# A graph network's kernel: tail products moved to the next span, list loads, buffer releases and zero fills moved

**Trace summary.** How to read it: one execution, slowest core, us unless ns; L and a number is a source line. 1 busy time by engine, 2 the same in 40 slices (tenths; PEclk the granted TensorE clock), 3 DMA queues, 4 the chain that set the end, 5 groups by cost and what they waited for, 6 DMA issues and landing times. The chain is left out here.

```text
span 5379.8 us, 152230 instructions
## 1 busy us (share of the span) xinstructions
PE 4535.3 (84%) x46690; PEld 3163.4 (59%) x46690; DVE 4347.7 (81%) x13787; ACT 2381.3 (44%) x6306; POOL 3234.5 (60%) x3352
## 2 busy tenths in 40 slices
PE   4588888888888888749995999989899995799995
PEld 2355555555555555427774777764677773577773
DVE  6588888888888888779996888865788886788886
ACT  6344444444444444544442444436444444444442
POOL 0477777777777777550001777761677773677771
PEclk9666666666666666557776999999999997999996
DMA  5544444444444444453334444444444445544446
GB/s 160 148 124 125 125 125 126 126 125 126 125 125 125 125 125 125 109 157 92 91 91 136 134 136 137 132 105 136 141 137 132 138 137 141 161 138 138 132 138 168
DMA packets 547982, 701.69 MB, mean 130 GB/s; under 512 B 216594, under 2 KB 431171, under 8 KB 547708
## 3 DMA queue, kind: packets, MB, share of 16 engines
q0 software_dynamic: 151440, 361.73, 25.9%
q1 hardware_dynamic: 396444, 338.77, 21.2%
HBM read 632.68 MB, written 67.40 MB: 130 GB/s over the span
## 5 line engine op out<-in xcount | busy, mean ns | idle before, releaser
L742 POOL DMA_INDIRECT at_kv<-kv_tab,at_idx x1568 | 1532.4, 977 | 482.1 <-issue 474.8
L2106 POOL DMA_INDIRECT ag_spill<-g_tab,ag_idx x1008 | 977.7, 970 | 830.4 <-DMA ag_idx<-spill_tab 529.1
L2291 ACT ACTIVATE ag_msg<-ag_pair 128x768 bf16<-128x768 f32 x1152 | 871.8, 808 | 1236.9 <-PE ag_pair L2221 1214.1
L2230 PE MATMUL ag_sum<-ag_hot,ag_msg 128*128 128x224 bf16 x10368 | 1095.7, 260 | 0.0
L2230 PEld LDWEIGHTS ag_sum<-ag_hot,ag_msg 128*128 128x128 bf16 x10368 | 950.5, 98 | 184.5 <-issue 183.5
L2143 DVE TENSOR_SCALAR ag_hot<-iota_win,ag_node 128x224 bf16<-128x224 bf16 x4032 | 832.4, 290 | 0.0
L2221 PE MATMUL ag_pair<-xs,ag_pick 128*32 128x384 bf16 x13824 | 675.9, 331 | 63.9 <-DVE ag_pick L2133 63.9
L2112 POOL DMA_INDIRECT ag_spill<-g_tab,ag_idx x576 | 556.0, 965 | 175.5 <-issue 163.3
L2160 DVE CAST ag_msg<-ag_pair 128x768 bf16<-128x768 f32 x576 | 547.6, 951 | 98.6 <-PE ag_pair L2221 96.5
L2221 PEld LDWEIGHTS ag_pair<-xs,ag_pick 128*32 128x32 bf16 x13824 | 319.9, 97 | 283.3 <-issue 84.7
L2133 DVE TENSOR_SCALAR ag_pick<-ag_pick,iota_p 128x1024 bf16<-128x1024 bf16 x432 | 223.4, 517 | 238.0 <-DMA ag_pick<-slot_tab 238.0
(11 more groups left out here) (336 smaller groups left out, 8223.1 us busy)
## 6 DMA issues: line engine op xcount, KB each, us to landing
ag_pick<-slot_tab SPq DMA_DIRECT2D x144, 768.0 KB
rk_hi_bc<-hi_tab SPq DMA_DIRECT2D x48, 832.0 KB
ag_spill<-g_tab,ag_idx POOLq DMA_INDIRECT x1584
at_attr<-attr SPq DMA_DIRECT2D x196, 128.0 KB, 2.6
at_qd<-q_tab SPq DMA_DIRECT2D x1568, 12.0 KB
at_kv<-kv_tab,at_idx POOLq DMA_INDIRECT x1568, 2.8
tr_dv<-dinv_tab SPq DMA_DIRECT2D x72, 256.0 KB
g_tab<-xs SPq DMA_DIRECT2D x48, 384.0 KB, 2.7
```

Of the source, the lines that this page charges most:

```text
L742: nc.gpsimd.indirect_dma_start(kv[:, s.slot, ch, :], None, env["kv_tab"], bass.IndirectOffsetOnAxis(ap=idx[:, s.slot, ch:ch + 1], axis=0)) ...
L2106: nc.gpsimd.indirect_dma_start(spill[:, k, o, :], None, table, bass.IndirectOffsetOnAxis(ap=idx[:, k, o:o + 1], axis=0)).then_inc(tail_in[ ...
L2230: last = nc.tensor.matmul(sum_ps[k][:, 0:WIN], row[:, part * DIM:(part + 1) * DIM], hot[:, k, ch, :], start=first and part == 0, stop=end ...
L2291: nc.scalar.activation(msg[:, p % (2 * GROUP), :, :], pair_ps[p % 3][:, :, 0:3 * DIM], ACT.Copy).then_inc(copied[p], 1)
```

**Old kernel.**

| what | before |
|---|---|
| runs | 5383.9, 5387.33, 5390.5 us |
| profiled execution | 5381.56 us, span 5379.8 us |
| busy share of the span | TensorE 84%, VectorE 81%, GpSimd 60%, ScalarE 44% |
| mean granted TensorE clock | 0.803 of full speed |
| attention's first and last q load | 196.0 and 2190.7 us |
| first gather of layer 0, last late gather of layer 2 | 2930.88 and 5296.12 us |

**Computes.**

```python
h = relu(layernorm(x))
q, k, v = h @ Wq.T, h @ Wk.T, h @ Wv.T                      # 8 heads of 16
scores = einsum('ehc,ehc->eh', q[dst], k[src]) / 4 + edge_attr @ We.T
x = x + segment_sum(v[src] * segment_softmax(scores, dst), dst)
h = relu(layernorm(x))
for W, b, g, beta in three_layers:                           # self loops added to src, dst
    msg = (h @ W)[src] * norm[:, None]
    h = batch_norm(relu(segment_sum(msg, dst) + b), g, beta) # no relu in the last
x = x + h
```

**Change tried.** The tail products of span s now run behind the spilled sums of s, a step later; the wait that protects the sum's buffer moves from them to the first `sums`, and `merge` waits for them too. The late path's zero fill moves ahead of the spans, and with it the release of the first late loads and gather; TensorE waits for the last merge instead. In layer 0 span 0's lists are loaded ahead of `xs`. In attention VectorE fills `qd` and `hot_w` instead of GpSimd, behind a first small table that no longer waits for the other constants; the load of `we` waits for its own fill alone, and the first loads of `qd` wait for its fill.

```diff
         q_in = [sem(f"q_in{k}") for k in range(2)]
+        q_zeroed, hot_zeroed = sem("q_zeroed"), sem("hot_zeroed")
         hot_widened, place_cast = sem("hot_widened"), sem("place_cast")
...
             "node_summed", "count_copied", "nodes_made", "scale_spread", "scaled", "placed", "added"))
-        MADE = 16
+        MADE = 14
         block = c.enter_context(nc.Block())
...
         def _(sp):
-            sp.wait_ge(made, 8)
+            sp.wait_ge(made, 1)
             for g in range(G):
...
                     s.freed(sp, q_spread, 2)
+                    if isinstance(s.n, int) and s.n == 0:
+                        sp.wait_ge(q_zeroed, 1)
                     alone(sp)
...
             nc.gpsimd.memset(we[:, :], 0.0).then_inc(made, 1)
-            nc.gpsimd.memset(qd[:, :, :, :, :], 0.0).then_inc(made, 1)
             nc.gpsimd.memset(sel_head[:, :, :], 0.0).then_inc(made, 1)
             nc.gpsimd.memset(sel_feat[:, :, :], 0.0).then_inc(made, 1)
-            nc.gpsimd.memset(hot_w[:, :, :], 0.0).then_inc(made, 1)
             nc.gpsimd.memset(scale_d[:, :], 1.0).then_inc(made, 1)
...
             nc.gpsimd.memset(turn[:, :], 0.0).then_inc(made, 1)
-            pool.wait_ge(made, 10)
+            pool.wait_ge(made, 8)
             for part in range(3):
-                pool.wait_ge(made, 10 + part)
+                pool.wait_ge(made, 8 + part)
                 nc.gpsimd.affine_select(out=sel_head[:, :, :].rearrange("p h (c w) -> p h c w", w=W),
...
         def _(dve):
-            dve.wait_ge(made, MADE)
             nc.vector.tensor_scalar(big_c[:, :, :], env["mask_c"][:, :].unsqueeze(1).to_broadcast([P, HEADS, C]), BIG,
                                     None, ALU.mult).then_inc(tables, 1)
+            nc.vector.memset(qd[:, :, :, :, :], 0.0).then_inc(q_zeroed, 1)
+            nc.vector.memset(hot_w[:, :, :], 0.0).then_inc(hot_zeroed, 1)
+            dve.wait_ge(made, MADE)
             b_sum, b_max = [None], [None]
...
             act.wait_ge(made, MADE)
+            act.wait_ge(hot_zeroed, 1)
             with passes(act, sh, env) as w:
...
         def _(sp):
-            if layer == 0:
+            def load_rows():
                 for p in range(PAIRS):
...
                 sp.dma_start(node[:, k, PLACE_C:PLACE_C + TAIL_C], env["rel_tab"][:, tail(s)]).then_inc(node_in[k], 16)
+                if layer == 0 and isinstance(s.n, int) and s.n == 0:
+                    load_rows()
 
...
                 dve.wait_ge(summed, s.nth)
+                dve.wait_ge(tail_summed, s.nth)
                 if not (isinstance(s.n, int) and s.n < 1):
...
 
+            nc.vector.memset(late_hot[:, :], 0.0).then_inc(late_done, 1)
             steps(dve, sh.SPANS, 2, [(1, copy(1)), (0, take(0)), (0, tail_part), (0, hot_part(0)), (1, copy(4)), (0, take(1)),
...
             dve.wait_ge(late_set, 2)
-            nc.vector.memset(late_hot[:, :], 0.0).then_inc(late_done, 1)
             with late_windows(dve) as w:
...
                     k = s.slot
+                    if p == 0 and not (isinstance(s.n, int) and s.n < 2):
+                        pe.wait_ge(added, 2 * s.nth - 4)
                     pe.wait_ge(copied[p], s.nth)
...
                 pe.wait_ge(tail_in[k], 16 * TAIL_C * s.use)
-                if not (isinstance(s.n, int) and s.n < 2):
-                    pe.wait_ge(added, 2 * s.nth - 4)
                 for o in range(TAIL_C):
...
                 else:
-                    order += [(1, sums(PAIRS - GROUP + i)) for i in range(GROUP)] + [(1, spilled), (0, tails)]
+                    order += [(1, sums(PAIRS - GROUP + i)) for i in range(GROUP)] + [(1, spilled), (1, tails)]
             steps(pe, sh.SPANS, 2, order)
+            pe.wait_ge(added, 2 * sh.SPANS)
             with late_windows(pe) as w:
```

**Predicted.** The prediction took GpSimd's gathers to set the pace. Gains of 33 (layer ends), 16 (late path), 14 (layer 0's lists) and 10 us (attention's start) sum to 73, near 5314 us; with 5 kept back 5319 us, range 5298 to 5350.

**Effect.** Run time stayed within half a per cent, up by 0.46%.

| what | before | after |
|---|---|---|
| runs on one chip | 5390.5 us median (5383.17 to 5398.31, 19) | 5423.47 us median (5391.79 to 5428.33, 19) |
| profiled execution | 5381.56 us, span 5379.8 us | 5425.44 us, span 5423.7 us |
| mean granted TensorE clock | 0.803 | 0.793 |
| attention: first gather, last gather | 198.6, 2207.6 us | 188.2, 2230.1 us |
| the three convolutions, from start to late addition | 735.0, 699.4, 698.3 us | 741.1, 706.3, 704.8 us |

The change is slower: the ratio after to before is 1.0046, with a 95% interval from 1.0032 to 1.0060. The 19 runs after lie in two groups, 13 at 5421.3 to 5428.3 us and 6 at 5391.8 to 5396.2 us; the profiled execution is one of the first group. In it attention loses 33 us between its first and last gather and starts 10 us earlier, and the convolutions lose 19.5 us.

A forecast was written before the change was run, and what follows sets the result against it.

The forecast's parts named there:

- I give nothing to the steady spans: Convolutions: GpSimd's gathers, about 13.8 us a span, set the pace, so ending TensorE's wait for tail columns gains nothing.
- The strongest way to slower: Convolutions: tail buffers free a span later, gathers wait 0.95 us on 144 spans, 137 us added, about 5450 us; slower 0.03.
- The ends of layers: Convolution layer ends: the last span's work no longer stands behind its tail products; 11 us a layer, 33 in all.
- TensorE does the last span while the last columns still come: Layer ends: landing, spilled sums and tails then leave about 4 us behind the last gather.
- The path behind it for left-over edges: Last sums to late addition: loads and gather done ahead cut 10.6 us to about 5, 16 us in all.
- Layer 0's lists: Layer 0's start: span 0's gathers hide under 24.07 us of row loads, gather 1 starts where gather 0 did; 14 us, once.
- Attention's start: Attention's first gather: fill done elsewhere and list loaded meanwhile, so it starts some 10 us earlier, once.
- the pace behind it is again that of gathers: Attention after its first gather: GpSimd's gathers set the pace, so the start's some 10 us are kept.

**Why the prediction was wrong.**

**The main cause.** The forecast was 5319 us, 68 us less than before, from terms that sum to 73 us; the kernel became 33 us slower. The largest part of the miss is one wait in the convolutions. The tail products read one-hot matrices that VectorE writes into two buffers. Moved a step later, the products free that buffer a step later too, and VectorE, whose order was left as it was, now stands idle for 1.2 us ahead of the fill in 137 of 144 spans (159.8 us). The copies behind it come later, TensorE's weight loads wait for them (52 times in about 35 spans, 0.6 us each), and a span takes 14.35 us in place of 13.95: 54 us in 135 steady spans. One move shows it: the change's edits in the convolutions, without those in attention, took 5392.2 us, and with VectorE's fill of these one-hots placed behind the merge as well they took 5343.44 us, 0.9929 of the time before [0.9915, 0.9944]. The Trainium skill, "Perfetto Trace Analysis", section "Identifying Performance Opportunities", says that the same gap repeating for a stretch of the kernel, on the engine that should be saturated, can mean that there is no room for the next tile's buffer. The trace agrees: VectorE has 34 such gaps in 500 us, each for a buffer.

**The step that failed** is "I give nothing to the steady spans". It was argued from GpSimd's gathers, which do set the pace before, and a move that only shortens a wait can't make them faster. But it can make something else slower. The strongest way to slower that the prediction named looked for the cost of later buffers at GpSimd: 0.95 us of waiting in each of 144 spans. GpSimd did come to wait for these buffers, but 12.1 us in about 35 spans, 0.35 us a span, and as a follower: with the one-hots filled behind the merge, and the tail products still a step later, its waits fell from 43.3 us in all three layers to 5.7. VectorE's one-hot buffer, which the same products free, was not asked.

**The ends of layers** were right in direction and too large. From the last span's first picks to the last product it was 22.2, 24.2 and 23.2 us and is 17.3 us in each layer: 18 us in all, where 33 were forecast. The step that failed is that TensorE does the last span while the last columns still come, which would leave about 4 us behind the last gather: in layer 0 TensorE begins that span only 4.9 us ahead of the last gather's end on GpSimd, and 12.4 us follow. The path behind it for left-over edges, 16 forecast, gave 12: from the last product to the end of the late addition it was 10.6 to 10.8 us a layer and is 6.8, where 5 were expected.

**Layer 0's lists** were forecast at 14 us and gave 3: the third span's picks start 71.6 us behind the layer's start in place of 74.6. Span 1's gathers were to start where those of span 0 did, 36.9 us behind the layer's start; they start at 44.6 us. Only span 0's lists went ahead. Those of span 1 still wait behind the row loads, which grew from 24.07 to 29.51 us, GpSimd idles 22.48 us for them, and VectorE's copies for span 0 stand behind its one-hots of span 1, so that TensorE waits 15.61 us.

**Attention's start** was forecast at 10 us and is 10.4. The step that failed is "the pace behind it is again that of gathers". Eight gathers of 0.947 us with 0.304 us of issue ahead of each are 10.0 us, a block takes 10.24, and before the change no engine waits for a gather there from 330 to 2100 us. The pace is that of VectorE, ScalarE and TensorE, and it follows the granted clock. One gather a block starts inside VectorE's multiplication of the gathered values by their weights and ends 0.82 us behind that instruction's end. Usually it starts 0.8 to 0.9 us into it, and is held for 0.24 us, which brings GpSimd into step. In ten stretches of some 51 us the granted clock stays at 1.2 GHz, half of full speed; before the change there is none behind 290 us. The multiplications then come later, the gather starts 0.1 to 0.3 us into them and is held for 0.8 to 1.0 us, and blocks take 10.9 us in place of 10.24. Between 400 and 2100 us the gathers' times beyond 0.947 us sum to 67 us, 39 before, and 47 gathers, all in such stretches or up to 45 us behind them, take over 1.3 us, none before; this difference of 27 us is most of the 33 us that attention lost in the profiled execution, and 13 of 19 runs took 31 us more than the other 6.

The low clock by itself slows the blocks. With that multiplication cut into four instructions, and all else of the change kept, four early blocks at 1.2 GHz have no gather over 1.04 us, and their multiplications come 10.69 us apart: 0.45 of the 0.65 us. That kernel took 5384.06 us, ratio to before 1.0006 [0.9997, 1.0015], no gather from 600 to 2100 us took over 1.21 us, and no run lay above 5387.66; but its long stretches at the low clock are gone too, so what the long hold adds is not shown, and neither is why the cut keeps the stretches away. The Trainium skill, "SBUF — State Buffer", section "SBUF: two separate sides", says that VectorE and GpSimd share a pair of ports as a lock, held for a whole instruction, which a VectorE instruction with two SBUF inputs takes against a GpSimd operation that reads SBUF; a gather reads its list there. The trace agrees: the multiplication with two such inputs holds gathers, and the reduction with one, of the same 1.22 us, leaves them at 0.95 us.

**The sum of what was measured.** The profiled execution after the change is 44 us longer than that before. The steady spans cost 54 us and attention's blocks 33; the ends of layers gave back 18 and 12 us, attention's start 10 and layer 0's lists 3. That is 44 us, so against the forecast sum of 73 us less the miss is 117 us: 54 the spans, 33 the blocks, 19 the ends and 11 the lists. By the medians of runs the change's edits in the convolutions alone are 10 us slower than before (1.0020 [1.0011, 1.0029]), and those in attention alone come out even (1.0006 [0.9997, 1.0014]), with runs from 5365 to 5398 us. What the moved fills have to do with the stretches stays open. Putting attention's start back to 199.4 us by five more fills, with the others still moved, left it slow (1.0036 [1.0023, 1.0049]), later starts of the kernel before left that one steady (1.0010 and 1.0008), and moving the fills alone brought stretches at the low clock and a scatter of 25 us. So it is not the time of the start; more is not shown. Nor is it shown why the runs of the whole change fall into two groups, while those of its edits in attention alone scatter and lose less.

**What to carry to other kernels.**

When a consumer moves a step later in a software pipeline, list every buffer that it reads, not only that of the transfers, and move the producers' fills behind it in their engines' order as well: here that one move turned 1.0020 into 0.9929. Before a stage is said to go at the pace of one engine, add up that engine's own times and ask who waits for it: attention's gathers came to 10.0 us a block of 10.24, and before the change nobody waited for them. Where a loop's clock can fall, look at its period all along and in several runs: a start earlier by 10 us was lost, in the profiled execution, to blocks that grew from 10.24 to 10.42 us in the mean. Cutting the long VectorE instruction that the gathers met made the runs as close together as before, though why is not shown.

**What the runs showed of the hardware.**

A gather by indirect DMA, 0.947 us by itself, that GpSimd starts inside VectorE's 1.22 us multiplication ends 0.82 us behind that instruction, wherever in it the gather started, as long as it would have ended sooner by itself: it took 1.16 us when it started 0.87 us into it, 1.91 us at 0.13 us. Cut into four, the multiplication takes 1.43 us and holds a gather that starts 0.05 us into it for only 0.23 us.

The granted clock held a loop of 10.24 us at a mean of 0.67 for hundreds of microseconds, and then left it at 0.50 for some 51 us. In the profiled execution six of these stretches come about 167 us apart: the first low block of three of them starts at 1062, 1229 and 1397 us.
